# The third early expert tile of a fused cross-attention and mixture-of-experts layer moves from plain float32 into the split-precision program of the late tiles

**Profile.** The page is one execution under the profiler, slowest core; times in us unless marked ns, Lnnn a source line. Parts: engine busy times, 40 slices in busy tenths (PEclk is TensorE's granted clock), DMA queues, the critical chain, the costliest instruction groups (busy, mean ns, idle before and its releaser), DMA issues.

```text
span 485.7 us, 8604 instructions
## 1 busy us (share of the span) xinstructions
PE 443.4 (91%) x3022; PEld 345.9 (71%) x3022; DVE 370.5 (76%) x696; ACT 296.1 (61%) x467; POOL 194.1 (40%) x199
## 2 busy tenths in 40 slices
PE   4898999998999898979999899999999999999991
PEld 3444555554555554558888899999989999999991
DVE  3867979899998989696732788868787797779860
ACT  4446656564747442255424878777877787777850
POOL 6493334273736463261741254222241422313331
PEclk9999999999999998689999999999999999999996
DMA  6356030403112023572566874967759758597400
GB/s 186 118 170 203 1 108 1 121 34 120 55 66 67 11 78 110 166 271 82 168 212 200 277 249 146 305 208 253 257 162 356 227 174 282 187 315 243 148 15 11
DMA packets 56331, 77.25 MB, mean 159 GB/s; under 512 B 9163, under 2 KB 47180, under 8 KB 56289
## 3 DMA queue, kind: packets, MB, share of 16 engines
q1 hardware_dynamic: 52272, 65.51, 42.1%
q0 software_dynamic: 4016, 11.20, 6.6%
HBM read 65.50 MB, written 11.77 MB: 159 GB/s over the span
## 4 chain that ended last, share of the span: by engine, by line
PE 73%; DVE 15%; ACT 6%; issue 3%; DMA 1%; SPq 0%; POOL 0%; ACTq 0%; DVEq 0%; POOLq 0%
PE O L1775 13%; PE S L1740 7%; PE T L1740 7%; PE S L1546 6%; PE X L1435 5%; DVE smax L1049 5%; PE S L1753 4%; DVE w_l L1335 3%; PE O L1435 3%; PE O L1687 3%; PE S L1479 3%; PE O L1529 2%; ACT w_h L910 2%; PE O L1531 2%; PE T L1509 2%
## 5 line engine op out<-in xcount | busy, mean ns | idle before, releaser
L735 POOL DMA_INDIRECT out<-o,o_idx x33 | 63.2, 1915 | 143.5 <-DVE o L1371 109.3
L1775 PE MATMUL O<-w_h,h_h 128*128 128x256 f32 x264 | 77.5, 293 | 1.8 <-DVE h_l L1357 1.8
L1775 PE MATMUL O<-w_l,h_h 128*128 128x256 f32 x264 | 74.6, 282 | 0.0
L1775 PE MATMUL O<-w_h,h_l 128*128 128x256 f32 x264 | 74.6, 282 | 0.0
L1340 DVE TENSOR_TENSOR w_l<-w_raw,w_h 128x2048 fp32r<-128x2048 f32 x20 | 45.8, 2290 | 12.0 <-ACT w_h L915 11.9
L1059 DVE RECIPROCAL rden<-den 128x512 f32<-128x512 f32 x16 | 53.6, 3347 | 0.9
L1775 PEld LDWEIGHTS O<-w_h,h_h 128*128 128x128 f32 x264 | 50.4, 191 | 2.5 <-issue 2.0
L1335 DVE TENSOR_TENSOR w_l<-w_raw,w_h 128x2048 fp32r<-128x2048 f32 (+1 forms) x21 | 45.7, 2182 | 8.1 <-ACT w_h L910 8.1
L1775 PEld LDWEIGHTS O<-w_l,h_h 128*128 128x128 f32 x264 | 50.5, 191 | 0.3
L1775 PEld LDWEIGHTS O<-w_h,h_l 128*128 128x128 f32 x264 | 50.3, 191 | 0.0
L1049 DVE TENSOR_REDUCE smax<-S 128x8 f32<-128x512 f32 x64 | 41.2, 685 | 11.6 <-PE S L1481 11.3
(11 more groups left out here) (259 smaller groups left out, 1182.1 us busy)
## 6 DMA issues: line engine op xcount, KB each, us to landing
w_raw<-W SPq DMA_DIRECT2D x46, 1024.0 KB, 7.3
g<-bins SPq DMA_DIRECT2D x16, 260.0 KB, 2.7
xt<-x SPq DMA_DIRECT2D x8, 512.0 KB, 3.6
pay<-x SPq DMA_DIRECT2D x8, 512.0 KB, 5.0
bins<-padding POOLq DMA_DIRECT2D x2, 1170.0 KB, 8.0
mi<-mask SPq DMA_DIRECT2D x8, 128.0 KB, 3.8
miT<-maskT SPq DMA_DIRECT2D x8, 128.0 KB, 4.7
g<-bins SPq DMA_DIRECT2D x7, 130.0 KB, 7.7
```

Source lines behind the costliest of these rows:

```text
L735: pool.indirect_dma_start(out=out_rows, out_offset=bass.IndirectOffsetOnAxis(ap=o_idx[b.h][:, t:t + 1], axis=0), in_=o_sb[b.h][:, t, :], i ...
L1775: mm = pe.matmul(O[t][:, 0:H], hh[b.h][:, f, z], ww[b.h][:, f, :], start=(f == 0 and n == 0), stop=(f == FC - 1 and n == 2))
```

**Starting point.**

| what | value |
|---|---|
| time, median of 3 (lowest, highest) | 485.94 us (485.9, 487.42) |
| the profiled execution's own time | 487.43 us |
| its span | 485.7 us |
| its mean granted TensorE clock | 0.978 |
| TensorE matmul busy | 443.4 us, 91% |
| VectorE busy | 370.5 us, 76% |
| ScalarE busy | 296.1 us, 61% |
| GpSimd busy | 194.1 us, 40% |
| TensorE's share of the chain that ended last | 73% |

**Task.**

```python
def _L0_ffn_ref(hidden_states, Wr, br, W1, W2):
    x = hidden_states.reshape(-1, h)
    route = jax.nn.sigmoid(x @ Wr + br)
    max_prob = jnp.max(route, axis=1, keepdims=True)
    max_ind = jnp.argmax(route, axis=1)
    for e in range(n_experts):
        mask = (max_ind == e)[:, None].astype(x.dtype)
        y = jax.nn.gelu(x @ W1[e], approximate=False) @ W2[e]
        out = out + mask * y
    out = out * max_prob
...
x = x + jnp.tanh(g_xattn[0]) * _L0_xattn_ref(_layernorm(x), ctx_1024, ctx_1024, mask_BxSxS2_if1, ...)
x = x + jnp.tanh(g_ffn[0]) * _L0_ffn_ref(_layernorm(x), Wr, br, W1, W2)
```

**Change tried.** The third early tile leaves the early program and becomes the first tile (k = 0) of the late one, whose tiles are now 21. It takes its place and its expert from the third column of `e_tab`; its rows are fetched with those of the two other early tiles, and its weights behind theirs, all ahead of the wait for `tab`. The first split of its weights waits for `tab_ready`. Single tiles are now those with k = 3, 6, ..., 18 and the last. The second half of the second layer of the second early tile is now what runs between the turn and the first layer of tile 0. The diff, cut to its core:

```diff
-EARLY, EBLK = 3, 5
+EARLY, NATIVE, EBLK = 3, 2, 5
...
-NT = PAIRS + SINGLES
-NTP = NT + 1
-EARLY_ON = (EARLY // 2, EARLY - EARLY // 2)
+NT = EARLY - NATIVE + PAIRS + SINGLES
+NTP = PAIRS + SINGLES + 1
+EARLY_ON = (NATIVE // 2, NATIVE // 2)
...
-        self.col = PAIRS + self.singles if self.n == 1 else k - self.singles
+        self.col = PAIRS + self.singles if self.n == 1 else k - 1 - self.singles
+        self.slot, self.slot_loads = (k + NATIVE) % NG, (k + NATIVE) // NG
...
 def tile_halves(k):
-    return 1 if k % 3 == 2 or k == NT - 1 else 2
+    return 1 if k and k % 3 == 0 or k == NT - 1 else 2
...
-        def expert_of(w):
-            return tab[0:1, 1, w.col:w.col + 1]
+        def entry(w, n):
+
+            return tab[0:1, n, w.col:w.col + 1] if w.k else e_tab[0:1, n, NATIVE:NATIVE + 1]
...
+                def load_w1(w):
+                    if w.k < 2:
+                        sp.wait_ge(s["e_l1"], NU * (w.k + 1))
+                    else:
+                        sp.wait_ge(s["w1_ready"], w1_count(w) - 2)
+                    load_weights(sp, 0, w, entry(w, 1))
+
+                def load_w2(a):
+                    if a.k < 2:
+                        sp.wait_ge(s["e_y_done"], 2 * (a.k + 1))
+                    else:
+                        sp.wait_ge(s["w2_ready"], a.k - 1)
+                    load_weights(sp, 1, a, entry(a, 1))
+
+                def load_tile_rows(a):
+                    if a.k >= NG:
+                        sp.wait_ge(s["o_ready"], Tile(a.k - NG + 1).v0)
+                    elif a.k >= NG - NATIVE:
+                        sp.wait_ge(s["e_sum"], 2 * (a.k - NG + NATIVE + 1))
...
                 for a in early:
                     early_rows(a)
+                load_tile_rows(tiles[0])
                 early_weights(early[0], 1)
                 load_rows(LAST)
                 early_weights(early[1], 0)
                 early_weights(early[1], 1)
-                early_weights(early[2], 0)
-                early_weights(early[2], 1)
+                load_w1(tiles[0])
+                load_w2(tiles[0])
 
                 sp.wait_ge(s["tab_ready"], 1)
                 for h in range(2):
                     sp.wait_ge(scat[h], 16 + 16 * T * NBLK // 2)
...
-                load_tile_rows(tiles[0])
-                load_w1(tiles[0])
-                load_w2(tiles[0])
+                load_tile_rows(tiles[1])
                 load_w1(tiles[1])
-                load_w1(tiles[2])
-                load_tile_rows(tiles[1])
-                load_w2(tiles[1])
-                load_tile_rows(tiles[2])
-                for k in range(2, NT):
+                for k in range(1, NT):
                     if k + 1 < NT:
                         load_w1(tiles[k + 1])
                     load_w2(tiles[k])
...
-                early_out(second, 0)
-                early_out(second, 1)
-                early_turned(third)
-                for u in range(NU):
-                    early_gelu(third, u)
 
                 def w1_high(w):
                     act.wait_ge(w1_in[w.h], 16 * (w.loads + 1))
+                    if w.k == 0:
+                        act.wait_ge(s["tab_ready"], 1)
...
                     if a is not None and a.k == 0:
-                        early_out(third, 0)
+                        early_out(second, 0)
                     if a is not None:
                         rows_high(a)
                     if a is not None and a.k == 0:
-                        early_out(third, 1)
+                        early_out(second, 1)
...
                 dve.tensor_copy(tab[:], row_f[:]).then_inc(s["tab_ready"], 1)
-                early_normalize(early[2])
...
-                for a in (second, third):
-                    early_turn(a)
-                    for u in range(NU):
-                        early_layer(a, u)
-                    early_result(a, 0)
-                    if a is second:
-                        early_result(a, 1)
+                early_turn(second)
+                for u in range(NU):
+                    early_layer(second, u)
+                early_result(second, 0)
...
                     if a is not None and a.k == 0:
-                        early_result(third, 1)
+                        early_result(second, 1)
```

More of the change, by code:

```diff
@@ L92, in tile_halves @@
 def tile_halves(k):
-    return 1 if k % 3 == 2 or k == NT - 1 else 2
+    return 1 if k and k % 3 == 0 or k == NT - 1 else 2
 class Early:
     def __init__(self, e):
-        self.e, self.h, self.m = e, (e + 1) % 2, e // 2
+        self.e, self.h, self.m = e, e % 2, e // 2
 def run_tiles(step):
@@ L183, in build @@
         e_tab = sb("e_tab", [P, 2, EARLY], i32)
-        e_idx = [sb(f"e_idx{e}", [P, 2], i32) for e in range(EARLY)]
+        e_idx = [sb(f"e_idx{e}", [P, 2], i32) for e in range(NATIVE)]
         e_xT = sb("e_xT", [P, HC, TT], f32)
@@ L353, in w1_parts @@
             return [slice(c, c + 1) for c in range(HC)] if w.k == 0 else [slice(0, HC)]
-        def expert_of(w):
-            return tab[0:1, 1, w.col:w.col + 1]
-        early = [Early(e) for e in range(EARLY)]
+        def entry(w, n):
+            return tab[0:1, n, w.col:w.col + 1] if w.k else e_tab[0:1, n, NATIVE:NATIVE + 1]
+        early = [Early(e) for e in range(NATIVE)]
         RB = [bank[n] for n in ("T1", "O0", "O1")]
@@ L446, in _ @@
                 run_blocks(step)
-                def early_weights(a, layer):
[L449 to L454, removed]
+                tiles = [Tile(k) for k in range(NT)]
+                def load_w1(w):
[15 more added lines that the diff above has]
+                        sp.wait_ge(s["e_sum"], 2 * (a.k - NG + NATIVE + 1))
+                    r = sp.value_load(entry(a, 0), min_val=0, max_val=BINS - a.w)
+                    sp.dma_start(g_sb[a.slot][:, 0:a.n], bins[bass.ds(r, a.w), :].rearrange("(n p) c -> p n c", p=P))\
+                      .then_inc(g_in[a.slot], 16)
+                def early_weights(a, layer):
                     load_weights(sp, layer, a, e_tab[0:1, 1, a.e:a.e + 1])
@@ L477, in _ @@
                     sp.wait_ge(scat[h], 16 + 16 * T * NBLK // 2)
[L479 to L502, removed]
-                load_tile_rows(tiles[0])
-                load_w1(tiles[0])
-                load_w2(tiles[0])
-                load_w1(tiles[1])
-                load_w1(tiles[2])
-                load_tile_rows(tiles[1])
-                load_w2(tiles[1])
-                load_tile_rows(tiles[2])
-                for k in range(2, NT):
+                load_tile_rows(tiles[1])
+                load_w1(tiles[1])
+                for k in range(1, NT):
                     if k + 1 < NT:
@@ L626, in scatter @@
                     if b.k == EBLK:
-                        for a in early:
-                            pool.wait_ge(g_in[a.e], 16)
+                        for i in range(EARLY):
+                            pool.wait_ge(g_in[i], 16)
                     for t in range(T):
@@ L879, in early_out @@
                                    scale=g_sb[a.e][:, t, C_COEF:C_COEF + 1]).then_inc(s["e_out"], 1)
-                first, second, third = early
+                first, second = early
                 early_turned(first)
@@ L1343, in normalize @@
                 def normalize(a):
-                    dve.wait_ge(g_in[a.k % NG], 16 * (a.k // NG + 2))
+                    dve.wait_ge(g_in[a.slot], 16 * (a.slot_loads + 1))
                     if a.k == 0:
-                        dve.wait_ge(s["e_turned"], EARLY)
+                        dve.wait_ge(s["e_turned"], NATIVE)
                     else:
                         dve.wait_ge(s["xeT_done"], a.k)
-                    g = g_sb[a.k % NG]
+                    g = g_sb[a.slot]
                     for t in range(a.n):
@@ L1365, in output @@
                 def output(b, t):
-                    g = g_sb[b.k % NG]
+                    g = g_sb[b.slot]
                     if t == 0:
@@ L1730, in first_layer @@
                     if a.k == 0 and HB[u] is RB[0]:
-                        pe.wait_ge(s["e_gelu"], NU * EARLY)
+                        pe.wait_ge(s["e_out"], 2 * NATIVE - 1)
                     if a.k and tile_halves(a.k - 1) == 1 and u >= 2:
@@ L1764, in second_layer @@
                         if b.k == 0:
-                            pe.wait_ge(s["e_out"], 2 * EARLY - 1 + t)
+                            pe.wait_ge(s["e_out"], 2 * NATIVE)
                         wait(pe, s["o_ready"], b.v0 if t or b.k == 0 or tile_halves(b.k - 1) == 1 else b.v0 - 1)
```

**Effect.** Run time went down by 1.2%.

The changed kernel took 479.26 us (median of 4, 479.17 to 480.41) against 485.92 us (median of 4, 485.87 to 487.42): a ratio of 0.9878, 95% interval 0.984 to 0.9916. The forecast was 483.1 us, 481.9 to 485.0. It is faster, as forecast, by 6.7 us instead of 2.8 us. The profiled execution took 479.17 us.

The account below looks back on a forecast made before the run. TensorE was taken to set the pace where the change acts. An added double tile of 12.18 us less a 15.22 us earlier start gave -3.0 us, so 483.1 us, 8 times in 10 between 481.9 and 485.0 us.

Parts of the forecast that it names:

- The path: From tile 2's second layer on TensorE sets the pace; the third tile's plain float32 stretch, 250.30 to 265.97 us, is all on it.
- The added double tile: In the late program, one more step of second layer, turn and first layer with high and low parts adds 12.18 us.
- The sum of the exchange: Added late double tile less the earlier start of the late program: 12.18 - 15.22 = -3.0 us.
- The split in time for the first layer: First late tile's weight parts, split in about 3.7 us after the table, ready at 248.9 us, before TensorE needs them at 250.75.
- The idle time in front of the first late tile's second layer cancels: Idle time before 273.53 us, hidden rows waiting behind two weight splits on VectorE, comes again at the new place.
- The next tile's weights, up to 1.3 us late: Next tile's first-layer weights land at 254.3 us, ScalarE would take them at about 253.0; up to 1.3 us lost once.
- the way to the other side: Next tiles' loads land some 5 us late, first late tile's second layer waits twice, kernel ends at 488 us; slower: 0.07.
- The direction: Whole kernel: faster by over 0.3% at chance 0.82, within 0.3% 0.11, slower by over 0.3% 0.07.

**Why the prediction was wrong in its time though its account of the exchange held.**

**The main cause.** The third of the early tiles, which run in plain float32, became the first of the late ones, whose products are three fp32r matmuls each. The measured 6.7 us are two things. About 3.3 us are this exchange. In the two traces first shown, the part from the end of the first half of tile 2's second layer (the second early tile's) to the last matmul is 3.13 us shorter; with a small load and the wait for it ahead of everything in both kernels it is 3.25 us shorter. In larger samples the changed kernel stood 3.1 us below the kernel before (10 executions, with 8 unused bytes more for each partition, against 31 of before, 481.38 to 484.51) and 2.5 us (12 against 23, 483.16 to 485.65), and 3.4 us at the same mean granted clock.

The other half was TensorE's clock in the particular executions that were compared. In the two traces it is 5.14 us, of which 4.97 us lie between 190 and 215 us: there the kernel before ran down to a clock of 0.50 twice and took 24.97 us, and the changed one kept 1.00 and took 20.00 us. The change didn't do that. The same changed program took 25.08 us there in another execution, in which it lost the clock and 5.5 us with it, and the kernel before, with four matmuls whose results nothing reads put into TensorE's waiting time, kept the clock there and took 19.99 us. The first four executions of the changed kernel all kept the clock, with means of 0.990 to 0.992; the profiled one of before had 0.978, and its other three took 485.87 to 485.94 us, where five later executions of the same program, between 485.80 and 485.94 us, all had 0.984. Run often enough, the kernel before took from 482.63 us (clock 0.992) to 488.59 us (0.979), and the changed one from 479.17 us (0.992) to 486.44 us (0.976). Set against the larger samples, the first median of before, 485.92 us, was 0.3 to 1.4 us high, and that of the changed kernel, 479.26 us, was 2.1 to 3.9 us low. Why all of its first four kept the clock, where only 5 of 22 later executions had 0.990 or more, stays open.

**The path: right.** The forecast had TensorE set the pace from tile 2's second layer on, with the third early tile's plain float32 stretch wholly on the path. From the second half of tile 2's second layer to the first late tile's second layer the chain took 26.68 us before and 11.48 us after, 15.20 us less; 15.22 had been forecast.

**The added double tile: right, 0.26 us too dear.** It was forecast at the 12.18 us that one step (second layer, turn, first layer of a tile of 256 rows) had taken before; two such steps instead of one took 24.10 us instead of 12.18 us, so it cost 11.92. The 12.18 us were those of a step behind a wait, whose first 18 matmuls took 2.39 us; in the step that follows another they took 2.16 us. The sum of the exchange was forecast at -3.04 us and came out at -3.28 us where it acts, -3.13 us up to the last matmul. What the saving is made of is in the rows too, though the forecast didn't say it. A layer of 16 products takes 2 x 3.45 us as plain float32 and 2 x 2.88 us as three fp32r matmuls each, which is 2.3 us for two layers; nearly all the rest of the 3.28 us is the hand-over of an early tile, in which TensorE turns the rows, waits 0.72 us for the copy and then needs 1.97 us for 8 matmul records instead of 1.73 us. The chain before, in front of the third tile's first layer:

```profile
250.31 0.44 PE O L1664 x4
250.74 0.72 issue
251.46 1.97 PE T L1435 x8
```

In the late program the turn lies between the two halves of another tile's layer and that wait is hidden.

**The split in time for the first layer: right.** The high and low parts of the moved tile's first weights were forecast to be ready 3.7 us behind the table; they were ready at 243.54 us, 3.5 us behind the table's 240.02 us, and TensorE was free for them at 245.62 us.

**The idle time in front of the first late tile's second layer cancels: right.** From the end of the early program's last matmul to that second layer, with the tile's first layer and TensorE's idle time in it, it is 7.56 us before (265.97 to 273.53) and 7.57 us after (245.62 to 253.19).

**The next tile's weights, up to 1.3 us late: it did not happen.** Asked for at 241.89 us, they landed 5.3 us later, and ScalarE reached them at 247.81 us. The median over all 46 weight loads, 7.3 us, was a poor price for one load: in the kernel that fetched the moved tile's weights late, the first of them landed in 4.81 us. Nor did the way to the other side come about, in which the next loads land 5 us late and the first late tile's second layer waits for them twice: that layer waited for VectorE's split of the hidden rows, and in the whole changed kernel ScalarE waited for a weight once, for 0.4 us.

**The step that failed.** The forecast took 485.94 us as a fixed time of the kernel before and subtracted the exchange from it: the part of the program that the change doesn't touch was to take the same time in both, so the granted clock was a term put at nothing, without a reason. It measured 5.14 us between the two traces and about 3.4 us between the two medians, as much as the exchange. The sign of it was in the page of before: a mean clock of 0.978, with clock slices that fall at about 182 to 218 us. With executions of before spread over 6 us and those of the changed kernel over 7 us, single ones can differ by anything from 3.8 us the other way (482.63 against 486.44) to 9.4 us (488.59 against 479.17); the range of 481.9 to 485.0 us had left the clock out. That four executions all kept the clock was luck of the sample, as far as is known. Subtracting 3.3 us from the larger samples' 484.5 and 485.7 us gives 481.2 and 482.4 us, where 481.4 and 483.2 us were measured.

**Where the clock is lost.** Every fall seen ahead of the last matmul stands behind a stretch in which TensorE waits: around the turning of the last block's maxima (idle from 188.9 to 190.3 us and from 190.9 to 191.6 us), at about 207 us, where TensorE waits 1.96 us, between the first and the second layer of the first late tile (1.8 us), and, with that tile's weights fetched late, ahead of its first layer. The first costs the most: in the execution of before that was profiled first, the chain from the turning of the maxima to the end of the next block of 16 matmuls took 14.7 us (190.31 to 204.99 us), in that of the changed kernel 11.1 us (190.14 to 201.22 us). The granted clock drops to 0.50, which is 1.2 GHz, for about 10 us there. The Trainium skill, page "TensorE: Matmul & The Clock Gate", section "Part 1: The HAM clock gate (the "warmup" mystery)", states that the clock is set by how busy TensorE has been recently, and that what watches this runs free and doesn't reset when the kernel starts, so that one and the same kernel has more or fewer slow matmuls from run to run. The traces agree that it varies from run to run: the same instructions, with the same 1.96 us busy of 4, kept 1.00 in one execution and fell to 0.50 in another. That it is a free run against the kernel's start which makes the difference is not shown here.

**The direction: right.** Faster by over 0.3% had a chance of 0.82. Every one of the four comparisons of the changed kernel, including those with the later start (against the kernel before without it) and with the 8 bytes, has a ratio of 0.9957 or less and an interval wholly below 1.

**What to carry to other kernels.**

Before a sum is subtracted from the time of before, look at the granted clock of the execution that gave the time; if TensorE has idle stretches that sometimes drop it, with only a few executions of each kernel the clock can double or hide a gain of 3 us, and executions should be compared at like clocks. Three fp32r matmuls took less of TensorE than one plain float32 product here (0.36 against 0.43 us at 128x256), so plain float32 is worth its place only where the split parts have no room or their copies no time. A tile can be moved into a pipelined program for the price of a steady step, as long as its fetches stay ahead of what the rest waits for.

**What the runs showed of the hardware that was not expected.**

The kernel before, unchanged, took 482.63 us in one execution and 488.15 us in another on the same chip, with a mean granted clock of 0.992 and 0.981, while TensorE's instructions are the same. No single long gap was needed for a fall: the one at 191.6 us stands behind two gaps of 1.38 and 0.66 us, in a stretch in which TensorE was busy for 1.96 us of 4. Filling one weak place of three is not shown to be a remedy: with the idle time at 189 us filled, the clock held there in the profiled execution and the slowest of 10 took 485.83 us against 488.15 us of 31, but another fall stood at 269 us, where 18 matmuls took 3.89 us instead of 2.39, and the median didn't move (484.54 against 484.51 us). And a wait that is made longer can have a second price: with the moved tile's weights fetched behind the table TensorE sat idle for 4.1 us (245.9 to 250.0), and the 24 matmuls behind it took 5.38 us instead of 2.88.
